# Edge one-hot sets of a pair's last step kept in a four-slot ring and read again by the next pair's first step

## What was changed

Every pair now ends its REST loop with the last edge tile that it touches, and that loop's four sets (S and three weighted S) go to one of four slots, by the number of the pair. The next pair's first step reads the sets that this pair left, if both touch that tile, and VectorE makes only its Q; if the tile isn't shared, the first step is given an empty Q. The step that was U1 is now "next": VectorE makes its S before REST, GpSimd makes all three weighted sets of it, and VectorE makes its Q after REST. ScalarE no longer scales a set for the first step. The tables of step numbers grow by a count of the preceding pair's tiles and by some arithmetic on one column, and three copies instead of one write them out. The order in which four key rows are turned is changed with the names of the columns. Of the diff the allocations, the widened tables' addressing and the argument lists are left out here.

```diff
-U0, U1, REST = range(3)
-Q_WIDE = (HW, GW, GW)
 SETS = 4 * P
-RING_AT = (0, SETS + HW, 2 * SETS + HW + GW)
-RINGW = 3 * SETS + HW + 2 * GW
+SLOTS = 4
+REST_AT = 2 * SETS
+Q_AT = REST_AT + SLOTS * SETS
+RINGW = (Q_AT + 2 * HW + 4 * GW + 1) // 2
...
-            at = par * RINGW + RING_AT[u] + part * P
+        def next_set(par, part):
+            at = par * SETS + part * P
             return ring[:, at:at + P]
-        def q_of(par, u):
-            at = par * RINGW + RING_AT[u] + SETS
-            return ring[:, at:at + Q_WIDE[u]]
+        def rest_set(i, part):
+            at = REST_AT + i % SLOTS * SETS + part * P
+            return ring[:, at:at + P]
+        def q_first(par):
+            return ring[:, Q_AT + par * HW:Q_AT + (par + 1) * HW]
+        def q_next(par):
+            at = Q_AT + 2 * HW + par * GW
+            return ring[:, at:at + GW]
+        def q_rest(par):
+            at = Q_AT + 2 * HW + (2 + par) * GW
+            return ring[:, at:at + GW]
...
@@ -603,21 +619,18 @@
             def weigh_pair(c, i, v):
                 n, par = c * PER + i, i % 2
-                w = w_col[:, par]
-                pool.tensor_copy(w, col[:, C_W1:C_W2 + 1, bass.ds(first_of(pool, v), 2)])
+                w = w_col[:, par, :]
+                pool.tensor_copy(w, col[:, C_W0:C_W2 + 1, bass.ds(low_of(pool, v), 1)].rearrange("p a o -> p (a o)"))
                 pool.drain()
-                wait(pool, s_hotS, n * 2 + 1)
+                wait(pool, s_hotS, n + 1)
                 pool.sem_inc(s_made, 1)
-                pool.tensor_scalar(sets_of(par, U0, 3), sets_of(par, U0, 0), w[:, 1, 0:1], 1.0,
-                                   ALU.mult, ALU.mult).then_inc(s_hotP, 1)
-                wait(pool, s_hotS, n * 2 + 2)
-                pool.sem_inc(s_made, 1)
-                pool.tensor_scalar(sets_of(par, U1, 2), sets_of(par, U1, 0), w[:, 0, 1:2], 1.0, ALU.mult, ALU.mult)
-                pool.tensor_scalar(sets_of(par, U1, 3), sets_of(par, U1, 0), w[:, 1, 1:2], 1.0,
-                                   ALU.mult, ALU.mult).then_inc(s_hotP, 1)
+                for k in range(3):
+                    m = pool.tensor_scalar(next_set(par, k + 1), next_set(par, 0), w[:, k:k + 1], 1.0,
+                                           ALU.mult, ALU.mult)
+                m.then_inc(s_hotP, 1)
             with long_loop(pool, NT) as c:
-                packed = pairs_of(pool, mybir.EngineType.Pool, c)
+                packed = pairs_of(pool, mybir.EngineType.Pool, c, "fixed")
                 for i in range(PER):
                     weigh_pair(c, i, packed[i])
                     if i == 6:
...
             def weigh_pair(c, i, v):
                 n, par = c * PER + i, i % 2
                 k_reg = step_of[mybir.EngineType.Activation]
-                s = first_of(act, v)
-                wait(act, s_hotS, n * 2 + 1)
-                act.activation(sets_of(par, U0, 2), sets_of(par, U0, 0), ACT.Copy, scale=one(col[:, C_W1, :], s)
-                               ).then_inc(s_hotA, 1)
-                with act.Fori(s + 2, end_of(act, v)) as t:
+                with act.Fori(high_of(act, v), end_of(act, v)) as t:
                     k = act.snap(k_reg, min_val=0, max_val=1 << 20)
                     wait(act, s_restS, k + 1)
-                    act.activation(sets_of(par, REST, 2), sets_of(par, REST, 0), ACT.Copy,
-                                   scale=one(col[:, C_W1, :], t))
-                    act.activation(sets_of(par, REST, 3), sets_of(par, REST, 0), ACT.Copy,
+                    act.activation(rest_set(i, 2), rest_set(i, 0), ACT.Copy, scale=one(col[:, C_W1, :], t))
+                    act.activation(rest_set(i, 3), rest_set(i, 0), ACT.Copy,
...
+             e_first, e_end, edges) = (tab_f[:, k, :] for k in range(19))
             for nb in range(2):
-                first, half, end, early, start, until, pair, edges = (
-                    tab_f[:, 8 * nb + k:8 * nb + k + 1] for k in range(8))
-                tiles_under(first, 0, 2 * nb, ALU.is_lt)
-                tiles_under(half, 0, 2 * nb + 1, ALU.is_lt)
-                tiles_under(end, 1, 2 * nb + 1, ALU.is_le)
-                chain(dve.tensor_scalar(first, first, float(ET - 1), None, ALU.min))
-                chain(dve.tensor_tensor(early, half, first, ALU.is_le))
-                chain(dve.scalar_tensor_tensor(out=end, in0=first, scalar=1.0, in1=end, op0=ALU.add, op1=ALU.max))
-                chain(dve.scalar_tensor_tensor(out=start, in0=first, scalar=1.0, in1=early, op0=ALU.add,
-                                               op1=ALU.subtract))
-                chain(dve.tensor_scalar(until, end, 1.0, None, ALU.add))
...
-                                               op1=ALU.add))
-                chain(dve.scalar_tensor_tensor(out=edges, in0=first, scalar=512.0, in1=end, op0=ALU.mult,
-                                               op1=ALU.add))
+                o = slice(nb, nb + 1)
+                tiles_under(first[:, o], 0, 2 * nb, ALU.is_lt)
+                tiles_under(half[:, o], 0, 2 * nb + 1, ALU.is_lt)
+                tiles_under(last[:, o], 1, 2 * nb + 1, ALU.is_le)
+                tiles_under(prev[:, o], 1, 2 * nb, ALU.is_lt)
+            chain(dve.scalar_tensor_tensor(out=f, in0=first, scalar=1.0, in1=last, op0=ALU.add, op1=ALU.min))
+            chain(dve.tensor_tensor(shared, prev, f, ALU.is_equal))
+            chain(dve.tensor_tensor(more, last, f, ALU.is_gt))
+            chain(dve.tensor_tensor(split, half, f, ALU.is_ge))
+            chain(dve.tensor_tensor(shared, shared, more, ALU.mult))
+            chain(dve.tensor_tensor(shared, shared, split, ALU.mult))
+            chain(dve.tensor_tensor(u_first, f, shared, ALU.mult))
+            chain(dve.tensor_tensor(g, f, shared, ALU.add))
+            chain(dve.tensor_tensor(inside, g, last, ALU.is_lt))
+            chain(dve.tensor_tensor(u_next, g, inside, ALU.mult))
+            chain(dve.scalar_tensor_tensor(out=rest, in0=g, scalar=1.0, in1=last, op0=ALU.add, op1=ALU.min))
+            chain(dve.tensor_scalar(end, last, 1.0, None, ALU.add))
+            chain(dve.scalar_tensor_tensor(out=pair, in0=rest, scalar=512.0, in1=end, op0=ALU.mult, op1=ALU.add))
+            chain(dve.scalar_tensor_tensor(out=fixed, in0=u_first, scalar=512.0, in1=u_next, op0=ALU.mult,
+                                           op1=ALU.add))
+            chain(dve.tensor_scalar(e_first, first, float(ET - 1), None, ALU.min))
+            chain(dve.scalar_tensor_tensor(out=e_end, in0=e_first, scalar=1.0, in1=last, op0=ALU.add, op1=ALU.max))
...
+            chain(dve.tensor_copy(tab[0:1, 4 * P:6 * P], ps[0:1, 3, 0:2 * P]))
+            assert chain.v == PREP_STEPS, (chain.v, PREP_STEPS)
             dve.wait_ge(s_std, 1)
             dve.reciprocal(rs_all, sd_all).then_inc(s_rs, 1)
...
-            def hot(n, par, u, t, s_S, s_Q):
-                key = one(col[:, C_S, :], t)
-                dve.tensor_scalar(sets_of(par, u, 0), iota1[:, 0:P], key, None, ALU.is_equal).then_inc(s_S, 1)
-                dve.tensor_scalar(sets_of(par, u, 1), iota1[:, 0:P], key, one(col[:, C_W0, :], t),
-                                  ALU.is_equal, ALU.mult)
-                dve.tensor_scalar(q_of(par, u), iota1[:, 0:Q_WIDE[u]], one(off_g, n), one(col[:, C_Q, :], t),
+            def edge_rows(into, t, s_S):
+                return dve.tensor_scalar(into, iota1[:, 0:P], one(col[:, C_S, :], t), None, ALU.is_equal
+                                         ).then_inc(s_S, 1)
+            def edge_cols(n, into, wide, t, s_Q):
+                dve.tensor_scalar(into, iota1[:, 0:wide], one(off_g, n), one(col[:, C_Q, :], t),
                                   ALU.add, ALU.is_equal).then_inc(s_Q, 1)
-            def hot_pair(c, i, v):
+            def hot_pair(c, i, v, fixed_):
                 n, par = c * PER + i, i % 2
                 k_reg = step_of[mybir.EngineType.DVE]
-                s = first_of(dve, v)
                 wait(dve, s_used, n * 2 + 1)
-                hot(n, par, U0, s, s_hotS, s_hotQ)
+                edge_cols(n, q_first(par), HW, high_of(dve, fixed_), s_hotQ)
+                u = low_of(dve, fixed_)
+                wait(dve, s_used, n * 2 + 2)
+                edge_rows(next_set(par, 0), u, s_hotS)
                 dve.reg_add(room, k_reg, 1)
-                with dve.Fori(s + 2, end_of(dve, v)) as t:
+                with dve.Fori(high_of(dve, v), end_of(dve, v)) as t:
                     wait(dve, s_restused, dve.snap(room, min_val=1, max_val=1 << 20))
-                    hot(n, par, REST, t, s_restS, s_restQ)
+                    edge_rows(rest_set(i, 0), t, s_restS)
+                    dve.tensor_scalar(rest_set(i, 1), iota1[:, 0:P], one(col[:, C_S, :], t), one(col[:, C_W0, :], t),
+                                      ALU.is_equal, ALU.mult)
+                    edge_cols(n, q_rest(par), GW, t, s_restQ)
                     dve.reg_add(k_reg, k_reg, 1)
```

(123 more changed lines are left out.)

## What the kernel has to compute

```python
def segment_sum(rows, dst): ...            # out[d] += rows of the edges with that dst
h = relu(layernorm(x))
x = x + sage2(sage1(h))                    # mean over incoming edges, counts needed
h = relu(layernorm(x))
x = x + segment_sum(edge_weight[:, None] * (h @ W)[src], dst) + b      # weights needed
h = relu(layernorm(x)); x = x + interaction(h, edge_attr, src, dst)    # counts needed
h = relu(layernorm(x)); x = x + h @ W_self + mean(top32(h @ W_neigh)[src], dst)
```

## Where the time went without the edit

| | |
|---|---|
| measured time, median of 3 runs | 1769.53 us (1767.42 to 1770.1) |
| the profiled execution | 1772.75 us, its span 1770.9 us |
| busy over the span | PE 92%, DVE 60%, ACT 39%, POOL 21% |
| matmuls of the build (L1348) | 2476, 424.1 us, mean 309 ns |
| VectorE's S (L969), weighted S (L970), Q (L972) | 619 of each, mean 282, 332, 376 ns |
| GpSimd's scaled S (L611, L615, L616) | 200 of each; L611 has 68.9 us of issue ahead of it |
| ScalarE's scaled S (L655; L660, L662) | 200; 219 of each |

### Profiler output for the unedited kernel

One profiled execution on the slowest core, in us unless ns is written; L12 is line 12 of the kernel. 1 busy time (PEld: TensorE's weight loads), 2 busy tenths in 40 slices (PEclk: granted clock), 3 DMA queues, 4 the chain that ended last, 5 costly groups with the idle time before them and its releaser, 6 DMA issues.

```text
span 1770.9 us, 43586 instructions
## 1 busy us (share of the span) xinstructions
PE 1634.4 (92%) x11007; PEld 1213.6 (69%) x11008; DVE 1067.5 (60%) x3434; ACT 696.6 (39%) x1918; POOL 363.3 (21%) x925
## 2 busy tenths in 40 slices
PE   2899899898898999999999999999989999987996
PEld 1444445454445777768887888888878888864885
DVE  6888999898896122233334666666626777774111
ACT  5777788787784111111111222222224444440000
POOL 0555567565562000000000000000002111110000
PEclk8899999999999999999998999999999999997998
DMA  4256565565658766643334665565522222211444
GB/s 128 68 135 159 131 166 149 135 171 131 170 135 222 221 201 185 186 148 119 121 130 140 177 181 153 165 182 163 153 79 78 77 77 77 77 57 45 154 152 147
DMA packets 353540, 245.55 MB, mean 139 GB/s; under 512 B 195242, under 2 KB 337382, under 8 KB 353510
## 3 DMA queue, kind: packets, MB, share of 16 engines
q1 hardware_dynamic: 353510, 245.19, 48.3%
HBM read 138.17 MB, written 99.31 MB: 134 GB/s over the span
## 4 chain that ended last, share of the span: by engine, by line
issue 64%; PE 18%; DVE 7%; POOL 4%; DVEq 3%; POOLq 2%; ACT 0%; ACTq 0%
PE ps L1348 8%; PE ps L1440 8%; DVE e_buf L969 2%; POOL work L630 2%; DVE e_buf L972 2%; DVE e_buf L970 2%; POOLq L608 1%; POOL e_buf L611 1%; PE ps L1394 1%; DVEq L969 1%; DVEq L972 1%; PE ps L1392 1%; DVEq L983 1%; POOL e_buf L616 0%; DVEq L970 0%
## 5 line engine op out<-in xcount | busy, mean ns | idle before, releaser
L1440 PE MATMUL ps<-arena 128*128 128x256 f16 (+1 forms) x5000 | 605.2, 274 | 13.3 <-DVE arena L1288 7.0
L1440 PEld LDWEIGHTS ps<-arena 128*128 128x128 f16 x5000 | 488.0, 98 | 110.9 <-issue 42.7
L1348 PE MATMUL ps<-e_buf 128*128 128x400 bf16 (+1 forms) x2476 | 424.1, 309 | 46.6 <-DVE e_buf L972 23.8
L1348 PEld LDWEIGHTS ps<-e_buf 128*128 128x128 bf16 x2476 | 205.9, 98 | 253.6 <-DVE e_buf L972 68.3
L1434 PE MATMUL ps<-arena 128*128 128x256 f32 x1250 | 280.9, 382 | 0.6 <-ACT arena L783 0.6
L1434 PEld LDWEIGHTS ps<-arena 128*128 128x128 f32 x1250 | 237.4, 192 | 33.1 <-ACT arena L783 1.3
L630 POOL TENSOR_TENSOR work<-work 128x256 f32<-128x256 f32 x75 | 54.9, 732 | 989.6 <-ACT work L828 989.6
L972 DVE TENSOR_SCALAR e_buf<-iota,off_g,front 128x400 bf16<-128x400 f16 (+1 forms) x619 | 232.5, 376 | 0.0
L970 DVE TENSOR_SCALAR e_buf<-iota,front 128x128 bf16<-128x128 f16 x619 | 205.2, 332 | 0.0
L969 DVE TENSOR_SCALAR e_buf<-iota,front 128x128 bf16<-128x128 f16 x619 | 174.8, 282 | 41.9 <-PE ps L1348 36.2
L615 POOL TENSOR_SCALAR e_buf<-e_buf,w_col 128x128 bf16<-128x128 bf16 x200 | 96.7, 484 | 122.0 <-DVE e_buf L969 121.0
(11 more groups left out here) (206 smaller groups left out, 1772.2 us busy)
## 6 DMA issues: line engine op xcount, KB each, us to landing
arena<-turned_blocks SPq DMA_DIRECT2D x75, 800.0 KB, 4.3
wgt_blocks<-arena SPq DMA_DIRECT2D x25, 1600.0 KB, 10.3
arena<-wgt_blocks SPq DMA_DIRECT2D x25, 1600.0 KB, 8.3
cnt_blocks<-work SPq DMA_DIRECT2D x25, 800.0 KB, 5.5
turned_blocks<-arena SPq DMA_DIRECT2D x25, 800.0 KB, 3.5
e_raw<-edge_features_padded SPq DMA_DIRECT2D x25, 576.0 KB, 7.9
edge_features_padded<-in_edge_attr SPq DMA_DIRECT2D x24, 512.0 KB, 9.8
out<-arena SPq DMA_DIRECT2D x24, 128.0 KB
```

The source lines that it names most:

```text
L1348: return pe.matmul(bank[:, 0:wide], sets_of(par, u, part), q_of(par, u), start=start, stop=True, skip_group_check=True)
L1440: m = pe.matmul(agg[par][:, 0:wide], BLK16[par][:, b * P:(b + 1) * P], ZH[zin(i)][:, b * ZW + part * D:b * ZW + part * D + wide], start=(b ...
```

## Timing with the edit

Run time went down by 3.2%.

| | before | after |
|---|---|---|
| measured time, median of 4 runs | 1769.82 us | 1713.99 us |
| ratio | | 0.968 (95% interval 0.9656 to 0.9704) |
| span of the profiled execution | 1770.9 us | 1713.1 us |
| first product of the build | 48.27 us | 52.83 us |
| first product of the first layer | 555.87 us | 489.01 us |

The change made the kernel 3.2% faster, 56 us. The profiled spans differ by 57.8 us: the stage gave 71.4, the longer tables ahead of it took 4.6, and 9.1 were lost behind it.

A forecast was written before the change was run, and what follows sets the result against it. VectorE bounds the build stage, then TensorE: 374 + 15 + about 20 + 45 makes 454 us for 506, a gain of 52; less 8 given back and 3.5 for tables, about 40. Predicted 1729 us, range 1712 to 1752.

The forecast's parts named there:

- VectorE bounds the stage: Build stage before the change: VectorE paces it, 2.16 us an undisturbed pair for nine instructions of 0.24 us each.
- TensorE takes over: Build stage after the change: VectorE's seven instructions would take 1.68 us a pair, so TensorE becomes the bound.
- TensorE's pace: Build stage: sixty matmuls, five pairs, back to back in 9.34 us; 1.87 us a pair, 374 us for 200.
- the forecast stage: Build stage after the change: 454 us in place of 506, a gain of 52 us.
- 8 given back: Build stage: 8 us lost to uneven turns of GpSimd and TensorE and to VectorE's later start.
- The stall at second loop steps: Build stage: about 20 us of stall before the 19 extra REST steps, which wait for the first one's use.
- The longer tables: Ahead of the build stage: the longer tables cost 3.5 us.
- the slower end by way of GpSimd: Build stage: GpSimd's three sets take 2.6 us a pair; stage 520 us, whole about 1788 us; slower by any way 0.05.
- the sum of sized terms: Build stage: 374 us matmuls, 15 us extra REST steps, about 20 us stall, 45 us float32 products.

## Afterwards

### Why the time fell by more than was predicted

**The main cause.** The build stage was paced by VectorE, which made three sets for each of the three steps of a pair of destination groups, nine instructions. The change takes three of the nine away. An undisturbed turn (eight pairs without a second REST step) then takes 15.5 us instead of 17.8, and TensorE is busy for all of them. Putting two idle instructions per pair back on VectorE lengthened the stage by 53.8 of the 71.4 us that it had lost; leaving two out of the kernel before, with the same work for the other engines, shortened its stage by 47.5 us, from 507.6 to 460.1. That VectorE bounds the stage and that TensorE takes over was right: leaving one more instruction of VectorE out of the changed kernel brought such a turn, 15.5 to 15.8 us there, down to 15.47 and no further.

**What was miscounted.** The prediction had two of nine instructions going, seven staying and 1.68 us a pair for VectorE. Three go and six stay: VectorE has 48 instructions in eight pairs where it had 74, and 1257 in the stage where it had 1857. At the prediction's 0.24 us each that is 1.44 us a pair. The forecast time didn't change by it, as TensorE's pace was the longer one either way. But with seven in the old arrangement the turn was 16.2 us and not 15.5, so that seven would have been enough to leave TensorE as the only bound is not shown, and the step came out partly by the uncounted third.

**The rest of the stage's gain.** Much of it lies in the pairs that touch one edge tile more than usual. There VectorE must wait for TensorE before it refills the loop's buffer. Going from the kernel before step by step, two instructions less gave 47.5 us; the new arrangement with the next step's S made late gave 9.6 more (450.5 us), and in it lie the third instruction, now GpSimd's, the ring, and one set per pair less for ScalarE; making that S ahead of the loop gave 14.3 (436.2). In another order the parts differ: 53.8 for two instructions, 5.9 for the place of S, and 11.7 for the rest, which no run takes apart. A slower VectorE hides some of the wait for GpSimd. The prediction had nothing for the last two parts. Why the kernel before without the two instructions has a turn of 16.2 us and not 15.5 is open; it has one VectorE instruction a pair more than the changed kernel, and its weight loads wait 14.1 and 9.6 us for ScalarE and GpSimd.

**The step that missed: TensorE's pace.** The prediction took 1.87 us a pair from sixty products in 9.34 us and got 374 us for 200 pairs. Once TensorE was the bound, sixty products took 8.65 us, 1.73 a pair, 346 us. These 28 us are more than the whole 26 by which the forecast stage (454 us, and 8 given back) exceeded the measured 436. The 9.34 us were no undisturbed ones. The products' row shows no gap, but the rows of TensorE's weight loads in the same stretch of the kernel before do (L1348 the product, L662 ScalarE's set, L972 VectorE's Q):

```profile
72.20 4.21 PEld L1348 LDWEIGHTS ps<-e_buf 128*128 128x128 bf16 x30
76.62 0.14 PEld L1348 LDWEIGHTS ps<-e_buf 128*128 128x128 bf16 x2 [0.20 <-ACT e_buf L662]
77.07 1.30 PEld L1348 LDWEIGHTS ps<-e_buf 128*128 128x128 bf16 x10 [0.32 <-DVE e_buf L972]
78.57 0.13 PEld L1348 LDWEIGHTS ps<-e_buf 128*128 128x128 bf16 x2 [0.20 <-ACT e_buf L662]
78.98 1.32 PEld L1348 LDWEIGHTS ps<-e_buf 128*128 128x128 bf16 x10 [0.27 <-issue]
```

The first thirty loads took 4.21 us; an estimate from that for the twelve of a pair is 1.68 us. From 76.6 us on each pair has two gaps of 0.2 to 0.3 us, with ScalarE, VectorE or issue named as the releaser, and the next pair's comes 1.95 us later (76.62, 78.57). TensorE was already being fed late there, and the long modelled durations of the products covered it.

**What was sized well.** The stall at second loop steps was put at 20 us; TensorE idles 19.0 us in 19 places. The longer tables were put at 3.5 us; the first product of the build came 4.6 us later (48.27 to 52.83). That the time of 1729 us was only 15 us too long is in part luck: the stage came out 26 us shorter than forecast, while the 9.1 us behind it, for which the sum had nothing, and 1.1 us more for the tables went the other way.

**GpSimd.** It was expected to need 1.9 us a pair, just under TensorE's turn, and 8 us were given back for that. Its three sets, now back to back behind one S, take 388 ns each on the mean, where the three were 441, 484 and 398 before, and in the stage it waits 149.3 us for VectorE. So the slower end by way of GpSimd, 2.6 us a pair, did not come about; only with the next step's S made late did TensorE wait for its sets, and that lengthened the stage by 14.3 us. The 8 us are nearly what remained between the sum of sized terms (346 + 15 + 19 + 45 = 425) and the 436 measured, but the cause is rather VectorE close behind TensorE: with one more VectorE instruction left out, the stage was 427.3 us.

**What was given back behind the stage.** The first layer's products start 66.9 us earlier, but from there to the end the changed kernel takes 9.1 us longer. By the last float32 product of the first layer the lead is 58.1 us (783.8 against 725.7), so nearly all of it is lost in that layer, in two parts. SyncE's queue shows the reason for the first. Before:

```profile
536.01 12.97 SPq L457 DMA_TRANSPOSE arena<-cnt_blocks  x2
549.13 2.43 SPq L465 DMA_DIRECT2D turned_blocks<-arena  x2
...
554.92 0.43 SPq L448 DMA_DIRECT2D cnt_blocks<-work  x1
```

After:

```profile
474.00 12.98 SPq L472 DMA_TRANSPOSE arena<-cnt_blocks  x2
487.14 2.42 SPq L480 DMA_DIRECT2D turned_blocks<-arena  x2
...
493.29 0.43 SPq L463 DMA_DIRECT2D cnt_blocks<-work  x1
```

The two transposes wait for an earlier block's store, and the last block's store stands in the queue behind them. This chain has a length of its own. Before, the last store left 0.9 us ahead of the first layer's products (554.92, 555.87); after, it leaves 4.3 us behind them (493.29, 489.01). VectorE's first reading of the layer waits for that store, as its buffer is the one that VectorE writes next; before, it waited for TensorE at that place. Timeline of VectorE, after:

```profile
500.89 0.16 DVE L1142 TENSOR_SCALAR rdeg<-ps 128x1 f32<-128x1 f32 x1 [9.72 <-DMA cnt_blocks<-work]
```

TensorE then idles 3.90 us for VectorE and 5.32 us for a block:

```profile
502.23 0.58 PE L1566 MATMUL ps<-scale,ones_row 1*128 1x2 f32 x2 [3.90 <-DVE scale L1100]
...
531.29 4.04 PE L1466 MATMUL ps<-arena 128*128 128x257 f16 x18 [5.32 <-DMA arena<-cnt_blocks]
```

The kernel before has neither wait, but two others of 3.13 and 3.46 us near there, so the two cost less than they last. At the weight product of the 24th of 25 node tiles the lead is still 63.7 us (770.85 against 707.13): this first part cost 3.1 us.

The other 5.6 us are lost at the layer's end. There VectorE stands still between two neighbouring instructions, TensorE idles behind it, and its clock falls after that:

```profile
715.51 0.16 DVE L1143 RECIPROCAL rdeg<-rdeg 128x1 f32<-128x1 f32 x1 [2.81 <-issue]
716.29 0.44 PE L1527 MATMUL ps<-ident,work 128*128 128x128 f32 x2 [3.78 <-DVE work L1145]
...
720.11 3.78 PE L1449 MATMUL ps<-W_early,work 128*128 128x512 f32 x4 [0.47 <-ACT work L747]
```

By engine, in the form used above:

```profile
716.29:724.70 8.41, 7.05 (x14) 3.37 (x14) 1.69 (x5) 1.54 (x4) 0.00 (x0) 0.59 0.00 2
```

The granted clock is 0.59 over these 8.41 us, so most of them ran at the 1.2 GHz level. In the kernel before TensorE waits 1.06 us at this place, the clock stays at 1.00 and the same four products take 1.98 us.

This was read from traces and not tested by a run of its own, but the other traces bear it out. With REST's weighted S left out of the changed kernel, both early waits are there (4.36 and 5.15 us) and the stop is not, and the part behind the stage is 1218.7 us, 3.7 more than before. With two instructions left out of the kernel before, TensorE waits 5.75 us for the same block, and that part is 1215.5 us. The stop stands in the changed kernel and in the one with the next step's S made late (TensorE idles 3.94 us there), and in none of the other five, so it need not belong to the change. Why VectorE stops is open.

### What to carry to other kernels

- Where one engine is busy for all of a turn and the others are not, each of its instructions is worth its distance, until the next engine is full. Count them in one turn of both profiles first: here 74 and 48 for eight pairs, where two less a pair had been counted on. Then put idle instructions of the same shape back to see how much of a gain is theirs: here two of the three brought back three quarters.
- Take the pace of the next bound from its own queue. A run of matmuls without a gap can still be fed late; the rows of the weight loads tell, and a stretch of them without a gap gives the safer floor (here an estimate of 1.68 us a pair, against 1.73 measured and 1.87 forecast).
- In a rotation of buffers with a serial exception (here a second step in the same buffer), make what slower helpers must scale ahead of the exception. It cost nothing in the common turn and gave 14 us in the rare one.

### What the runs showed of the hardware

A float32 operation of GpSimd on two tensors holds up VectorE. In the kernel before, VectorE's S, 0.24 to 0.31 us otherwise, takes 0.70 us when it starts with the other, and the next one starts as that ends:

```profile
305.03 0.66 POOL L601 TENSOR_TENSOR arena<-arena 128x256 f32 x1
305.04 0.70 DVE L969 TENSOR_SCALAR e_buf<-iota,front 128x128 bf16<-128x128 f16 x1
...
305.66 0.30 DVE L970 TENSOR_SCALAR e_buf<-iota,front 128x128 bf16<-128x128 f16 x1
```

The Trainium skill, "SBUF — State Buffer", section "SBUF: two separate sides", says that the port pair that VectorE and GpSimd share is an exclusive lock for a whole instruction, taken by a GpSimd instruction or by one of VectorE in a 2-port mode or with two inputs in SBUF, and that the other blocks. This trace agrees for the float32 operation, with 0.70 us beside 0.66. It does not show that for GpSimd's scaling of a bf16 set: one runs from 302.44 to 302.90 us of the kernel before, and a Q that VectorE starts inside it, at 302.62, takes its usual 0.35 us. Which mode VectorE's instructions ran in, no run shows. The float32 operation comes once in eight pairs and takes about 0.4 us of VectorE's time; what it costs in the changed kernel, where VectorE is off the bound, was not tested.
